# Product with V of the first head pair ahead of the scores of head 1, in a two-layer attention kernel

## What was changed

TensorE's list in a stage had `scores(i+1, 1)`, then `weigh(i-1, 0)` and `weigh(i-1, 1)`. Now `weigh(i-1, 0)` comes first, then `scores(i+1, 1)`, then `weigh(i-1, 1)`. In stages with g = 2 the turn of the reciprocal norms of q, `turn_rq`, was between the scores and the first product; now it is ahead of both. No instruction is added or taken away, and no wait is changed.

```diff
                     ffn_up(i - 6, evacuated)
                     ffn_gate(i - 6)
-                if has(1):
-                    scores(i + 1, 1)
                 if g == 2 and pre:
                     turn_rq((i - g) // QT + 1, i - 1 if has(-2) else 0)
                 if has(-1):
                     weigh(i - 1, 0)
+                if has(1):
+                    scores(i + 1, 1)
+                if has(-1):
                     weigh(i - 1, 1)
                 if g == 3 and proj:
                     turn_x(i + 7, gated)
```

## What the kernel has to compute

```python
dist2 = q_norm2 + k_norm2_t - 2.0 * qk
denom = jnp.maximum((1.0 - q_norm2) * (1.0 - k_norm2_t), EPS)
cosh_arg = jnp.maximum(1.0 + 2.0 * dist2 / denom, 1.0 + EPS)
scores = -(jnp.arccosh(cosh_arg) / (sqrt_c + EPS)) / math.sqrt(HEAD_DIM)
attn = jax.nn.softmax(scores, axis=-1)
out = jnp.einsum('bhls,bhsd->bhld', attn, v)
# then out @ Wo.T + bo + (query @ Wb.T + bb), residual, layernorm,
# a gated feed-forward block, residual, layernorm
```

## Where the time went without the edit

| | |
|---|---|
| median of three runs | 1735.79 us |
| profiled execution, its own time | 1732.07 us |
| its span in the trace | 1730.3 us |
| busy: TensorE, VectorE, ScalarE, GpSimd | 1055.5, 1332.9, 1148.6, 479.6 us |
| span 300 to 1100 us, in the middle of layer 0 (23 stages): VectorE and ScalarE busy | 698.25 and 705.17 of 800 us |
| same stretch: TensorE busy, granted clock, DMA share | 468.45 us, 0.65, 0.83 |

### One profiled run, no edit

The page is one execution under the profiler, slowest core; times in us unless marked ns, Lnnn a source line. Parts: engine busy times, 40 slices in busy tenths (PEclk is TensorE's granted clock), DMA queues, the critical chain, the costliest instruction groups (busy, mean ns, idle before and its releaser), DMA issues. The chain is left out here.

```text
span 1730.3 us, 12901 instructions
## 1 busy us (share of the span) xinstructions
PE 1055.5 (61%) x3638; PEld 467.9 (27%) x3638; DVE 1332.9 (77%) x2234; ACT 1148.6 (66%) x876; POOL 479.6 (28%) x460
## 2 busy tenths in 40 slices
PE   2254455655655665565555555555506988979897
PEld 1010112222222222222222222223204454454544
DVE  5887779889988988988988987753584968869721
ACT  1498987998989889898898799994103323333331
POOL 3114214214114211411421401100362552624400
PEclk8555665666665676667666665566757989999999
DMA  1777986897888887798688778862000000000000
GB/s 41 171 171 154 188 170 146 172 176 160 170 168 160 181 162 166 164 190 158 147 187 171 164 160 165 177 139 74 0 0 0 1 0 13 0 1 13 0 13 13
DMA packets 107077, 194.96 MB, mean 113 GB/s; under 512 B 74080, under 2 KB 85088, under 8 KB 86496
## 3 DMA queue, kind: packets, MB, share of 16 engines
q0 software_dynamic: 18432, 134.23, 38.2%
q1 hardware_dynamic: 88544, 59.55, 15.9%
HBM read 40.39 MB, written 2.36 MB: 25 GB/s over the span
## 5 line engine op out<-in xcount | busy, mean ns | idle before, releaser
L1347 DVE SCALAR_TENSOR_TENSOR u<-scores,u 128x1024 f32<-128x1024 f32 x256 | 301.2, 1218 | 37.8 <-PE scores L442 35.0
L442 PE MATMUL scores<-op_qk 64*128 64x512 bf16 x512 | 204.4, 518 | 171.1 <-DVE u L1347 160.5
L1328 DVE TENSOR_SCALAR u<-recip_q_bc,recip_k 128x512 f32<-128x512 f32 x512 | 238.0, 527 | 42.9 <-DMA v<-u 36.7
L806 ACT ACTIVATE w<-w,curvature_sb 128x2048 f32<-128x2048 f32 x128 | 245.8, 1991 | 0.4
L800 ACT ACTIVATE w<-v 128x2048 f32<-128x2048 f32 x128 | 234.0, 1898 | 0.4
L675 PE MATMUL scores<-u,qk_rows 128*128 128x512 f32 x512 | 221.7, 595 | 0.0
L1068 POOL DMA_DIRECT2D v<-u x128 | 115.3, 930 | 353.7 <-ACT u L781 285.5
L454 PE MATMUL bc_pv<-w,v_group 128*9 128x512 f32 x1024 | 205.7, 665 | 1.2 <-ACT w L806 0.9
L1356 DVE SCALAR_TENSOR_TENSOR v<-u 128x2048 f32<-128x2048 f32 x64 | 161.4, 2525 | 0.0
L675 PEld LDWEIGHTS scores<-u,qk_rows 128*128 128x128 f32 x512 | 98.0, 192 | 124.2 <-issue 122.7
L779 ACT ACTIVATE v<-u 128x2048 f32<-128x2048 f32 x64 | 121.7, 1902 | 11.1 <-DVE u L1347 10.7
(11 more groups left out here) (268 smaller groups left out, 1904.4 us busy)
## 6 DMA issues: line engine op xcount, KB each, us to landing
v<-u POOLq DMA_DIRECT2D x128, 1024.0 KB, 9.0
recip_q_bc<-recip_q_rows SPq DMA_DIRECT2D x32, 1024.0 KB, 5.3
op_qk<-qk_rows SPq DMA_TRANSPOSE x128, 5.5
qk_rows<-in_h SPq DMA_DIRECT2D x2, 1024.0 KB
out_x<-x_res SPq DMA_DIRECT2D x8, 256.0 KB, 2.2
x_in<-in_x SPq DMA_DIRECT2D x24, 64.0 KB, 3.7
qk_rows<-in_w SPq DMA_DIRECT2D x3, 256.0 KB
u<-in_x SPq DMA_DIRECT2D x8, 64.0 KB, 2.0
```

The lines of the kernel that those rows point to most:

```text
L442: ins = nc.tensor.matmul(SC[half][:, c, :], OP[64 * e:64 * e + 64, p, 1, kt * P:(kt + 1) * P], OP[64 * e:64 * e + 64, p, 0, :], start=True ...
L806: nc.scalar.activation(W[:, j, :], W[:, j, :], ACT.Exp, scale=NEGS2 if j in TWO_ROOTS else NEGS).then_inc(S["e_done"], 1)
L1328: ins = nc.vector.tensor_scalar(U[:, j, kt * SEQ:(kt + 1) * SEQ], RAS[:, j, :], rb, 1.0 / EPS, ALU.mult, ALU.min)
L1347: nc.vector.scalar_tensor_tensor(u, SC[half][:].rearrange("p a b -> p (a b)"), 0.0, u, ALU.max, ALU.mult).then_inc(S["u_done"], 1)
```

## Forecast, written ahead of the run

The prediction took ScalarE as nearly full in layer 0, with VectorE pacing some stages. About 3 us a sequence, 25 us for eight, less a little for the first and last stages, gave 1714 us, range 1686 to 1740 us.

## On the chip

The edit hardly moved the run time (-0.32%).

The changed kernel takes 1728.91 us (median of 20 runs, 1722.4 to 1735.99), against 1736.05 us for the kernel before on the same chips: a ratio of 0.9968, 95% interval 0.9956 to 0.998. By the ratio it is faster by about 6 us (the medians lie 7.1 us apart), a quarter of the 22 us forecast. The profiled execution took 1724.19 us with a span of 1722.4 us. Lines of the new kernel stand one lower from the edit on (the logarithm is L801, the score step of VectorE L1348).

The account below looks back on a forecast made before the run.

Parts of the forecast that it names:

- TensorE's product holds up ScalarE, some 3 us a stage, and can start at once: Layer 0, table load ahead of the logarithms: waits 69.8 us over 23 stages for the product with V, which could begin at 634.96.
- VectorE pays for it in a later step on head 1: Stage shown: scores of head 1 come later, so VectorE's step starts some 1.7 us later, partly absorbed by its 1.49 us wait.
- 3 us for g = 0 and -0.3 us for g = 3: Gains counted per stage of a sequence: 3 us at g = 0, a loss of near 0.3 us at g = 3.
- 0 for g = 2: Stages with g = 2: near 0 us gain, as the turn of the norms holds up first product and scores of head 1.
- the 0.5 us forecast for g = 1: Stages with g = 1: a gain of near 0.5 us counted in each sequence.
- The sum, 25 us for eight sequences: Stage gains together: about 3 us a sequence, 25 us for eight, less a little for the first and last stages.
- The way to the other side, VectorE pacing most stages: New wait ahead of VectorE's head 1 step costs about 0.5 us in each of 32 stages: 1752 us; chance of slower 0.19.

## Looking back

### Why the prediction of 1714 us missed: the product behind the turn gave the gain back

The forecast was 22 us; measured were about 6 us (ratio 0.9968, interval 0.9956 to 0.998). A sequence takes four stages, g = 0 to 3, and the main cause is in those with g = 2. There TensorE turns (transposes) the reciprocal norms of q ahead of the product with V, and so the product waits for VectorE, which makes these norms. VectorE takes 40.5 us from its first step on them to the reciprocal, before and after. Behind the turn the product of the first pair now runs mostly at TensorE's lower clock level: in the sequence traced from its start to ScalarE's logarithms, which wait for it, there are 5.72 us instead of 3.70. In the mean the way from VectorE's reciprocal to the logarithms grew from 4.88 to 6.42 us in each sequence.

Runs with another order at g = 2 and the new order in the other stages show what it takes to avoid this: the product has to stand ahead of the turn and of the scores too. The changed kernel (turn, product, scores of head 1) took 1728.91 us; scores, turn, product 1727.4 us; scores, product, turn 1728.65 us; product, scores, turn 1715.88 us, 20 us below the kernel before. In the kernel before, the turn moved behind the product gave 1732.59 us: there the scores still stand ahead of the product. That 1715.88 us lies near the forecast is in part luck: a sequence of that kernel is 1.5 us shorter than before (138.32 against 139.81 us), half of what the forecast counted, and the rest of its lead comes ahead of the first logarithms at g = 2 (4.7 us) and in the last five stages of layer 0 (5.3 us).

- *TensorE's product holds up ScalarE, some 3 us a stage, and can start at once.* Right. In the stage that the forecast read, the product began at 634.50 us, behind the feed-forward matmuls, and ScalarE's wait went from 3.62 us to nothing. Over the whole run ScalarE's wait for the product fell from 95.2 to 59.4 us.
- *VectorE pays for it in a later step on head 1.* Right as to the place: its wait for scores grew from 35.0 to 75.0 us, and ScalarE's wait for VectorE's result `v` from 15.0 to 38.9 us. But VectorE's wait for a result of ScalarE (`stats_b`, of a layernorm) fell from 68.4 to 28.3 us, so the new wait mostly took the place of another.
- *3 us for g = 0 and -0.3 us for g = 3.* The sum held, the split did not. From the logarithms of g = 2 to those of g = 0 the time fell by 2.43 us, and g = 3 and g = 0 each gained a little over 1 us of it. At g = 0 the wait for the product fell by 3.8 us, but 2.2 us came back as ScalarE's wait for `v`.
- *0 for g = 2.* This is the step that failed. From the logarithms of g = 1 to those of g = 2 the time rose by 2.68 us in the mean (39.02 to 41.70), while the 0.5 us forecast for g = 1 came in the mean (32.41 to 31.87). Together the two lost some 2.2 us: 1.54 us in the way from VectorE's reciprocal to the logarithms, told above, 0.54 us ahead of VectorE's norms (most of it in two of six sequences, at g = 1, where VectorE waited 1.48 and 1.21 us for the DMA that adds the roots), and 0.08 us in VectorE's own work. The forecast saw that the turn holds up the product, and took that as no gain. It did not ask how long the product takes behind an idle TensorE.
- *The sum, 25 us for eight sequences.* A sequence became 0.28 us shorter, not 3 us. Of the 7.4 us by which the last logarithms came earlier, 6.8 us were won in the last five stages, which prepare no next sequence and so have no turn.
- *The way to the other side, VectorE pacing most stages.* It did not come as a loss. VectorE does set the pace of one stretch of each sequence, the 40.5 us to the reciprocal, which the change left as it was. Giving VectorE its scores early at g = 2 (the old order there, the new one elsewhere) took 1727.4 us, not told apart from the changed kernel's 1728.91, and the new order in those stages alone left the time as it was (ratio 0.9997).

The Trainium skill, "TensorE: Matmul & The Clock Gate", Part 1, says that the default state of TensorE's clock is throttled and that activity releases it. The trace agrees as far as it goes: 0.50 granted over the feed-forward matmuls, with TensorE idle for 4.89 us ahead of them, and 1.00 in the product of the kernel before. Work in TensorE's idle time ahead of the turn did not settle the level here: with the scores back there the product was slow in five of six sequences, and with four added matmuls there in four of six (1723.7 us). What decides the level at that place in a given sequence stays open, and with it how much of the loss belongs to the change of order and how much to where the stage falls.

### What to carry to other kernels

When an engine's idle time is to be closed by an earlier product, follow the gain to the next place where the order of one queue ties that product to another engine's slow chain (here a small transpose ahead of it, once in four stages); what is won elsewhere can be lost in front of it. Move such a transpose behind the urgent work in the same edit, and keep the urgent work first (1715.88 us here, 1728.65 us with the scores ahead of it). In a kernel whose TensorE is idle a good part of the time, price matmuls on the critical path at both clock levels: the 16 of this product took 3.61 us at the full level, and 4.35 to 6.38 us where they began at the lower one.

### What the runs showed of the hardware

The clock level at one and the same place differed between sequences of one execution, with the same instructions in TensorE's list ahead of it. With the order scores, product, turn at g = 2 the 16 matmuls of the product took 3.61 us in three of six sequences and 5.53 to 6.04 us in the other three. With the new order at g = 2 alone the clock was up again in a stretch in which TensorE did little. The second row below has 0.24 us of matmuls in 2.20 us and a granted clock of 0.87 (each row: the stretch and its length, busy us and instructions of TensorE, its weight loads, VectorE, ScalarE and GpSimd, then granted clock, DMA share and GB/s):

```profile
702.80:707.60 4.80, 2.92 (x12) 2.63 (x12) 4.80 (x7) 4.05 (x3) 2.21 (x4) 0.50 1.05 215
707.60:709.80 2.20, 0.24 (x2) 0.11 (x1) 2.06 (x7) 0.49 (x1) 0.22 (x1) 0.87 0.89 186
709.80:713.40 3.60, 3.60 (x18) 0.75 (x18) 2.18 (x5) 0.26 (x1) 2.56 (x6) 1.00 1.05 218
```

In the changed kernel, with much the same work ahead (2.85 us of matmuls in 4.80 us, then 0.43 in 2.40), the granted clock of the second stretch was 0.50. So the level at that place could not be told from the work just ahead of it.
